# An attention layer with a three-cycle coupled feed-forward: the third cycle computed in another form, and work of the next block moved forward

## What was changed

The third cycle's input becomes A1 + g2*(Z - g1*Y). A1 is kept in eight buffers of its own instead of the four rotating ones. Z - g1*Y overwrites Z: VectorE forms chunks 0 to 4 after the second cycle's input, and chunks 5 to 7 between the first chunks of the third cycle's input. Layer two of the next block's first cycle stands between layers three and four of this block's third cycle; all its gelus come before that. The dense pieces and their evictions are placed anew. The output steps of the block before (final_a, final_v) move to the end of the block. The diff follows; the line that declares the semaphores is left out.

```diff
@@ -154,10 +154,10 @@
     h3 = at("h3", 1024, BF16, 168192)
     th = at("th", 512, F32, 170240)
     tmp = [at("tmp%d" % i, 512, F32, 172288 + 2048 * i) for i in range(4)]
-    tmv = [at("tmv%d" % i, 512, F32, o) for i, o in enumerate((205056, 207104, 30720))]
+    tmv = [at("tmv%d" % i, 512, F32, o) for i, o in enumerate((207104, 30720))]
+    A1 = [at("A1%d" % i, 512, F32, o) for i, o in enumerate(
+        (18944, 20992, 23040, 25088, 27136, 61440, 63488, 205056))]
     G = [at("G%d" % i, 1536, F32, 49152 + 6144 * i) for i in range(2)]
-    al2 = at("al2", 512, F32, 61440)
-    be2 = at("be2", 512, F32, 63488)
     sL = [at("sL%d" % i, 1024, F32, 180480 + 4096 * i) for i in range(3)]
     oT = [at("oT%d" % i, 1024, F32, 192768 + 4096 * i) for i in range(3)]
@@ -411,7 +411,6 @@
             q = 3 * n
             f = [IDX[("YZ"[i // 8], n + 1, i % 8)] for i in range(16)] if n + 1 < NB else []
             if n > 0:
-                layer2(q, range(8))
                 for i in f[0:1]:
                     dense(i)
                 layer3(q)
@@ -433,28 +432,43 @@
                 dense(f[4])
                 dense(f[5])
                 f = f[6:]
-            layer2(q + 1, range(0, 4))
+            layer2(q + 1, range(0, 2))
             for i in f[0:1]:
                 dense(i)
-            layer2(q + 1, range(4, 8))
+            layer2(q + 1, range(2, 5))
             for i in f[1:2]:
                 dense(i)
-            layer3(q + 1)
+            layer2(q + 1, range(5, 8))
             for i in f[2:3]:
                 dense(i)
+            layer3(q + 1)
+            for i in f[3:4]:
+                dense(i)
             layer4(q + 1)
-            gap = 4 if n > 0 else 2
-            for i in f[3:3 + gap]:
+            for i in f[4:6]:
                 dense(i)
-            f = f[3 + gap:]
-            for j in range(4):
+            f = f[6:]
+            for j in range(3):
                 layer2(q + 2, range(2 * j, 2 * j + 2))
                 for i in f[j:j + 1]:
                     dense(i)
-            for i in f[4:5]:
-                dense(i)
+            if n > 0:
+                layer2(q + 2, range(6, 7))
+                for i in f[3:4]:
+                    dense(i)
+                layer2(q + 2, range(7, 8))
+                for i in f[4:5]:
+                    dense(i)
+            else:
+                layer2(q + 2, range(6, 8))
+                dense(f[3])
             layer3(q + 2)
+            if n + 1 < NB:
+                layer2(q + 3, range(8))
             layer4(q + 2)
+            if n > 0:
+                for i in f[5:6]:
+                    dense(i)
     def scalar_program(a):
@@ -530,8 +544,8 @@
             a.wait_ge(sA, u + 1)
             if q >= 2:
                 a.wait_ge(sL2, q - 1)
-            a.activation(h1[q % 2][:, k * 512:(k + 1) * 512], tmp[k % 4][:, :],
-                         AF.Gelu, bias=pk[:, B1C + k:B1C + k + 1]).then_inc(sHB, 1)
+            src = A1[k] if c == 1 else tmp[k % 4]
+            a.activation(h1[q % 2][:, k * 512:(k + 1) * 512], src[:, :], AF.Gelu, bias=pk[:, B1C + k:B1C + k + 1]).then_inc(sHB, 1)
         def gelu2(q):
             a.wait_ge(sL2, q + 1)
@@ -601,7 +615,7 @@
             q = 3 * n
             f = [IDX[("YZ"[i // 8], n + 1, i % 8)] for i in range(16)] if n + 1 < NB else []
             prev = [4 * (n - 1) + i for i in range(4)] if n > 0 else []
-            gelu2(q)
+            more = n + 1 < NB
             if n > 0:
                 for i in f[0:1]:
                     evict(i)
@@ -609,13 +623,9 @@
                 for i in f[1:2]:
                     evict(i)
                 tanh(q)
-                for i in f[2:3]:
-                    evict(i)
-                gelu_next(q + 1, 0)
-                for i in f[3:4]:
-                    evict(i)
-                f = f[4:]
+                f = f[2:]
             else:
+                gelu2(q)
                 evict(f[1])
                 gelu3(q)
                 evict(f[2])
@@ -627,59 +637,83 @@
                 tanh(q)
                 a.wait_ge(sGP, 3)
                 a.activation(gth[:, :], TB[:, 0:2], AF.Tanh, bias=cc[:, 1:2], scale=0.5).then_inc(sGA, 1)
-                evict(f[4])
-                gelu_next(q + 1, 0)
-                evict(f[5])
-                f = f[6:]
-            for k in range(1, 6):
-                gelu_next(q + 1, k)
+                f = f[4:]
+            gelu_next(q + 1, 0)
             for i in f[0:1]:
+                evict(i)
+            gelu_next(q + 1, 1)
+            for i in f[1:2]:
+                evict(i)
+            gelu_next(q + 1, 2)
+            gelu_next(q + 1, 3)
+            for i in f[2:3]:
+                evict(i)
+            gelu_next(q + 1, 4)
+            gelu_next(q + 1, 5)
+            for i in f[3:4]:
                 evict(i)
             gelu_next(q + 1, 6)
             gelu_next(q + 1, 7)
             gelu2(q + 1)
-            for j in prev[0:1]:
+            for i in f[4:5]:
+                evict(i)
+            gelu3(q + 1)
+            for i in f[5:6]:
+                evict(i)
+            tanh(q + 1)
+            if more:
+                gelu_first(n + 1, 0)
+                gelu_first(n + 1, 1)
+            for i in f[6:7]:
+                evict(i)
+            gelu_next(q + 2, 0)
+            if more:
+                gelu_first(n + 1, 2)
+            for i in f[7:8]:
+                evict(i)
+            f = f[8:]
+            gelu_next(q + 2, 1)
+            if more:
+                gelu_first(n + 1, 3)
+            gelu_next(q + 2, 2)
+            if more:
+                gelu_first(n + 1, 4)
+            for i in f[0:1]:
+                evict(i)
+            gelu_next(q + 2, 3)
+            if more:
+                gelu_first(n + 1, 5)
+            gelu_next(q + 2, 4)
+            if more:
+                gelu_first(n + 1, 6)
+            for i in f[1:2]:
+                evict(i)
+            gelu_next(q + 2, 5)
+            if more:
+                gelu_first(n + 1, 7)
+            for i in f[2:3]:
+                evict(i)
+            gelu_next(q + 2, 6)
+            if n > 0:
+                for i in f[3:4]:
+                    evict(i)
+                f = f[4:]
+            else:
+                f = f[3:]
+            gelu_next(q + 2, 7)
+            gelu2(q + 2)
+            for i in f[0:1]:
+                evict(i)
+            gelu3(q + 2)
+            for j in prev[0:3]:
+                final_a(j)
+            if more:
+                gelu2(q + 3)
+            tanh(q + 2)
+            for j in prev[3:4]:
                 final_a(j)
             for i in f[1:2]:
                 evict(i)
-            gelu3(q + 1)
-            for i in f[2:3]:
-                evict(i)
-            tanh(q + 1)
-            gap = 4 if n > 0 else 2
-            g, f = f[3:3 + gap], f[3 + gap:]
-            for j in prev[1:2]:
-                final_a(j)
-            for i in g[0:1]:
-                evict(i)
-            for j in prev[2:3]:
-                final_a(j)
-            for i in g[1:-1]:
-                evict(i)
-            gelu_next(q + 2, 0)
-            gelu_next(q + 2, 1)
-            if gap > 1:
-                for i in g[-1:]:
-                    evict(i)
-            for k in range(2, 8):
-                if n + 1 < NB and k % 2 == 0:
-                    gelu_first(n + 1, k // 2 - 1)
-                gelu_next(q + 2, k)
-                if k % 2 == 1:
-                    for i in f[k // 2 - 1: k // 2]:
-                        evict(i)
-            for i in f[3:4]:
-                evict(i)
-            gelu2(q + 2)
-            for i in f[4:5]:
-                evict(i)
-            for j in prev[3:4]:
-                final_a(j)
-            gelu3(q + 2)
-            tanh(q + 2)
-            if n + 1 < NB:
-                for k in range(3, 8):
-                    gelu_first(n + 1, k)
         for i in range(4):
             final_a(4 * (NB - 1) + i)
@@ -754,48 +788,53 @@
         def cycle_two(n):
             g1 = G[n % 2][:, 0:512]
             y, z = yY[n % 2], zZ[n % 2]
-            u0 = 16 * n
             v.wait_ge(sG, 3 * n + 1)
             v.wait_ge(sEV, EVN[IDX[("Z", n, 7)]])
+            if n >= 1:
+                v.wait_ge(sHB, 16 * n)
             for k in range(9):
                 if k < 8:
-                    if u0 + k >= 4:
-                        v.wait_ge(sHB, u0 + k - 3)
+                    if k >= 4:
+                        v.wait_ge(sA, 16 * n + k - 3)
                     v.tensor_tensor(tmp[k % 4][:, :], z[:, k * 512:(k + 1) * 512], g1, ALU.mult).then_inc(sM, 1)
                 if k >= 1:
                     v.wait_ge(sM, 16 * n + k)
-                    v.tensor_tensor(tmp[(k - 1) % 4][:, :], tmp[(k - 1) % 4][:, :],
+                    v.tensor_tensor(A1[k - 1][:, :], tmp[(k - 1) % 4][:, :],
                                     y[:, (k - 1) * 512:k * 512], ALU.add).then_inc(sA, 1)
+        def second_product(n, ks):
```

(58 more changed lines are left out.)

## What the kernel has to compute

```python
# attention over the 16 heads of each token, then
x = layernorm(x + attn(x) @ Wfc.T)
out = x
gf = global_net(mean of x over the sequence)
for _ in range(3):
    tf = coupling_net(out)            # 1024 -> 1024 -> 512 -> 256 -> 1, gelu between, sigmoid last
    g = 0.1 + adaptive_range * (0.7 * gf + 0.3 * tf - 0.5) * 2.0
    o_r, o_i, p_r, p_i = split(out, 4)
    out = out + g * concat([p_r, -p_i, -o_r, o_i])
x = layernorm(x + out)
```

## The kernel as it stood

| | |
|---|---|
| median of 3 runs | 1357.05 us (1353.82 to 1360.72) |
| profiled execution: its own time | 1356.57 us |
| profiled execution: span of the slowest core | 1355.0 us (all cores 1340.4 to 1355.0) |
| TensorE busy | 1131.5 us (84%) |
| ScalarE busy | 780.1 us (58%) |
| VectorE busy | 666.5 us (49%) |
| the 24 tanh of the three cycles in 8 blocks | first at 834.6 us, last at 1325.9 us |

### Its profile

One profiled execution on the slowest core, in us unless ns is written; L12 is line 12 of the kernel. 1 busy time (PEld: TensorE's weight loads), 2 busy tenths in 40 slices (PEclk: granted clock), 3 DMA queues, 4 the chain that ended last, 5 costly groups with the idle time before them and its releaser, 6 DMA issues.

```text
span 1355.0 us, 22013 instructions; the slowest of 8 cores (1340.4 to 1355.0 us)
## 1 busy us (share of the span) xinstructions
PE 1131.5 (84%) x5914; PEld 545.7 (40%) x5914; DVE 666.5 (49%) x1176; ACT 780.1 (58%) x2065; POOL 119.5 (9%) x381
## 2 busy tenths in 40 slices
PE   1287999999989999999996869898989899899760
PEld 0133554545545555555543434333333333333210
DVE  0001465656656566566564654436354454637372
ACT  0023666666666666666753565567666666667553
POOL 1000000000000000000010000030303021121201
PEclk9688999999999999999997989999999999999875
DMA  9957546556465564655787112032314224120214
GB/s 164 168 74 123 95 104 127 114 141 115 113 139 119 138 109 118 143 118 130 138 170 175 63 48 56 0 79 75 100 60 110 72 84 108 49 94 32 94 46 157
DMA packets 181142, 140.91 MB, mean 104 GB/s; under 512 B 117128, under 2 KB 154248, under 8 KB 179088
## 3 DMA queue, kind: packets, MB, share of 16 engines
q1 hardware_dynamic: 178080, 117.57, 35.7%
q0 software_dynamic: 2944, 21.92, 9.9%
HBM read 94.24 MB, written 50.38 MB: 107 GB/s over the span
## 4 chain that ended last, share of the span: by engine, by line
PE 49%; DVE 14%; ACT 13%; issue 12%; DMA 10%; DVEq 1%; ACTq 0%; POOL 0%; POOLq 0%; SPq 0%
PE D L318 29%; DMA v_scr<-Vs 7%; PE S L340 6%; ACT Pe L467 4%; PE S L237 3%; PE T L340 3%; PE AV L340 3%; ACT h L541 2%; DVE nm L693 2%; DMA wv<-wv 2%; DVE Pn L703 2%; DVE st L729 2%; PE T L250 2%; DVE s L723 2%; ACT h L549 1%
## 5 line engine op out<-in xcount | busy, mean ns | idle before, releaser
L467 ACT ACTIVATE Pe<-S,nm 128x128 bf16<-128x128 f32 x512 | 180.9, 366 | 116.3 <-DVE nm L693 115.1
L318 PE MATMUL D<-xT,w 128*128 128x512 bf16 x768 | 186.9, 381 | 0.1
L318 PE MATMUL D<-wv,xT 128*128 128x512 bf16 x512 | 126.7, 396 | 54.0 <-DMA wv<-wv 28.0
L693 DVE TENSOR_REDUCE nm<-S 128x4 f32<-128x512 f32 x128 | 87.9, 687 | 146.3 <-PE S L237 145.5
L340 PE MATMUL S<-h,w 128*128 128x512 bf16 x384 | 121.3, 399 | 37.4 <-ACT h L533 37.4
L237 PE MATMUL S<-KX,QX 72*128 72x128 bf16 x512 | 137.8, 403 | 6.3 <-DMA KX<-Ks 6.3
L500 ACT ACTIVATE PT<-T 128x512 bf16<-128x512 bf16 x128 | 76.4, 597 | 111.8 <-PE T L250 110.1
L318 PE MATMUL D<-wfc,attT 128*128 128x512 bf16 x512 | 124.2, 387 | 9.1 <-DVE attT L712 8.8
L533 ACT ACTIVATE h<-tmp,pk_sb 128x512 bf16<-128x512 f32 x128 | 90.6, 720 | 67.4 <-DVE tmp L797 38.5
L318 PE MATMUL D<-xT,wq 128*128 128x512 bf16 x512 | 124.7, 390 | 4.5 <-ACT Vs L479 4.5
L318 PE MATMUL D<-xT,wk 128*128 128x512 bf16 x512 | 119.8, 379 | 0.0
(11 more groups left out here) (128 smaller groups left out, 1664.9 us busy)
## 6 DMA issues: line engine op xcount, KB each, us to landing
xr<-xr SPq DMA_DIRECT2D x32, 512.0 KB, 5.3
s_scr<-s SPq DMA_DIRECT2D x32, 512.0 KB, 3.6
sL<-s_scr SPq DMA_DIRECT2D x32, 512.0 KB, 5.1
out<-oT SPq DMA_DIRECT2D x32, 384.0 KB, 2.6
xT<-xT POOLq DMA_DIRECT2D x8, 1024.0 KB, 11.3
v_scr<-Vs SPq DMA_DIRECT2D x32, 256.0 KB
V<-v_scr SPq DMA_DIRECT2D x128, 64.0 KB
QX<-Qs SPq DMA_DIRECT2D x32, 256.0 KB, 5.7
```

Source lines behind the costliest of these rows:

```text
L318: mm = te.matmul(out, l, r, start=(k == 0), stop=(k == 7))
L467: ins = a.activation(Pe[u % 3][:, g * 128:(g + 1) * 128], S[u % 2][:, g * 128:(g + 1) * 128], AF.Exp, bias=nm[:, j:j + 1], scale=1.0, accu ...
L693: v.tensor_reduce(nm[:, j:j + 4], S[u % 2][:, :].rearrange("p (g t) -> p g t", g=4), AX.X, ALU.max, negate=True).then_inc(sNM, 1)
```

## Expected

TensorE was taken to set the pace, a block at about 64.1 us. About 6 us come and 3.7 go, 2.3 a block, 14 over six or seven blocks; 1357 + 14 + 2 gives 1373 us, range 1349 to 1388.

## Measured

Slower: a run takes 2.3% more time than it did.

The changed kernel takes 1389.23 us (median of 4 runs, 1387.59 to 1390.8) against 1355.43 us for the kernel before in the same comparison. The ratio is 1.0229, 95% interval 1.0202 to 1.0256: it is slower by 2.3%. The two medians differ by 33.8 us, the spans of the two profiled executions by 31.1 us (1355.0 and 1386.1 us). In some runs the cores of a die show a lower granted clock and the time is some per cent longer; the medians and ratios in this text are over the runs without that.

What follows compares the result with a forecast made beforehand.

Steps and rivals of the forecast that it cites:

- the order on ScalarE in the third cycle: Third cycle: pieces evicted right before the gelu TensorE wants next; 3 us for two waits, about 1.3 us for milder cases.
- 3 us for two such waits: Third cycle: twice an eviction and gelu with no other matmuls between make TensorE wait, 1.5 us each.
- 1.3 us for milder ones: Third cycle: two milder cases of evictions ahead of wanted gelus add about 1.3 us.
- Layer two of the next block ahead of layer four: Third cycle: layer two of the next block covers the gelus before layer four, saving about 2.5 us a block.
- The second cycle: Second cycle: three dense pieces instead of two among the chunks, VectorE no longer waits for gelus; saves 1.2 us.
- VectorE's spacing in the third cycle: Third cycle's first chunks: less dense cover and leftover products between chunks; waits of 4 us against 1.5 before.
- four operations, 2.4 us, apart: Third cycle: chunks one to three come 2.4 us apart on VectorE, at 0.6 us an operation.
- about 6: Total of waits the change adds in the third cycle, in us a block, against 3.7 saved.
- The end of the kernel: Last block: 4 us for three output steps before the last tanh, less 2 for the shorter third cycle; adds 2 us.
- a shorter third cycle: Last block: the third cycle is shorter, taking 2 us off the 4 us for output steps.
- The rival: VectorE's head start and covered layer four outweigh the waits, evictions hidden: 2 to 3 us saved, 1340 us; faster, chance 0.22.
- head start: Third cycle: VectorE's first chunk comes after three operations (1.81 us) instead of 5.3 us after g's start.

Runs made afterwards that it cites:

- all three edits: Changed kernel with third-cycle evictions one gelu later, all second products first, and the last block's output steps early: 1337.4 us, ratio 0.9835 to the kernel before.

## Review

### Why the prediction was right in its direction and too small

It was put at 1373 us, with a range of 1349 to 1388 us. The measured 1389.23 us is slower, as forecast, but about twice as far from the kernel before and 1.2 us above the range.

**The main cause of the measured loss is the order on ScalarE in the third cycle.** The change puts the eviction of a dense piece directly ahead of the gelu of the chunk that TensorE wants right behind that piece. ScalarE waits for the piece, evicts, applies the gelu, and TensorE waits for that: 1.50 us ahead of chunks six and seven and 0.64 us ahead of chunk five, in each of blocks 1 to 6. With these evictions put one gelu later and nothing else touched, the kernel took 1361.91 us instead of 1389.23, 27 of the 34 us of loss, and a block 62.85 us instead of 67.25. The kernel before takes 63.87 us a block. The prediction gave this 3 us for two such waits and 1.3 us for milder ones; the run gave back 4.4 us a block, so this step was right.

The Trainium skill, "Trainium Architecture — The Big Picture", section "Inside one NeuronCore", says that each engine has its own instruction stream and that engines synchronize only through semaphores. The trace agrees: TensorE stood still for 1.50 us until ScalarE's gelu was done, and ScalarE for 3.05 us until TensorE's piece was. That ScalarE does not pass over a waiting eviction, the trace shows too: the gelu's input had been ready for microseconds while it sat idle.

**Layer two of the next block ahead of layer four hides the gelus of layer three.** This was given 2.5 us a block, and the third cycle's wait of 2.45 us ahead of layer four is gone in every block with a next one. This step was right. In the six and a half blocks from 870 to 1290 us the waits of layer four's matmuls for their gelus fell from 21.3 us to none.

**The second cycle was expected to give 1.2 us.** The recorded waits in it, layer four's included, fell only from about 2.4 to 2.1 us. From tanh to tanh it grew from 20.88 to 22.04 us, but holds one dense piece more, which takes 1.72 us: a gain of 0.6 us, half of what was forecast. The prediction overlooked that here too an eviction stands ahead of a wanted gelu, with one chunk of cover: 0.64 us at chunk six.

**VectorE's spacing in the third cycle was expected to raise the waits from 1.5 to 4 us.** The trace of the changed kernel shows 1.25, 1.65 and 1.65 us where chunk three is held by VectorE, 4.55 us in place of 1.13. In four of six blocks, with some us at the lower granted clock behind chunk one, chunk three waits only 0.64 us, and for an eviction. The step that was mis-sized is "four operations, 2.4 us, apart": it took 0.6 us for each operation, but the subtraction waits for the product right ahead of it and starts 0.86 us after it, so chunks come 2.7 us apart. With all products formed ahead of the third cycle, a block took 2.15 us less and the kernel 1372.39 us.

**The sum was mis-added.** Its own terms, 2.5 us more for the spacing, 3 and 1.3 us, make 6.8 us and not "about 6". Against the 3.7 us that the second cycle and layer four were to save, that is 3.1 us a block, and the measured growth is 3.4 us. This alone would have put the forecast some 5 us higher.

**The end of the kernel was the term furthest off.** It was put at 2 us: 4 us for three output steps ahead of the last tanh, less 2 us for a shorter third cycle. From the last block's first tanh to the end it grew by 8.5 us. The part that was forecast came about as forecast: the last third cycle, from tanh to tanh, takes 27.65 us instead of 25.84, 1.8 us more. What was put at nothing is the way behind the last tanh, 36.5 us instead of 29.1. The prediction did not follow the output steps into SyncE's queue, where the last g is sent only after the store of a tile that is still being loaded: 6.7 us from g to its sending instead of 0.7.

With those output steps put back where they had stood, the way from the last gelu of layer three to the sending of g was 3.1 us again instead of 13.1, and the kernel still took 1386.58 us, no shown gain. The coefficients that the steps need now come only 24 us after the last block's first tanh instead of 0.4, and ScalarE stood still for them for 7.62 us. The change itself makes 8.5 of these us, since it brings that tanh forward. So the late place was the price of coefficients that come late.

**The rival, that head start and covered layer four would win, needed "the evictions hidden".** With the evictions hidden, all products formed early and the last block's output steps moved back, the kernel took 1337.4 us, 0.9835 of the kernel before (0.9812 to 0.9858). The rival had named 1340 us. The idea of the change was sound; the place of the evictions and that of the leftover products cost more than it gave. What the output steps add to this is not shown: in this kernel, too, TensorE stood 12.30 us in the last block behind a step that waited for its coefficients.

A block of this kernel takes 4.0 us less than in the kernel before. How much of that comes from the new form and how much from the moved layer two was not run apart; the vanished wait of 2.45 us would be the larger part. Some of it is clock: in four of six blocks of the kernel before, the granted clock fell to the lower of its two levels for a few us behind that wait (mean 0.97 over the block), and these blocks take 64.3 to 64.5 us, against 62.7 and 62.8 us for the two without. With all three edits it rounds to 1.00 in all six. An estimate from these lengths, 1.6 to 1.7 us in four of six blocks, is 1.1 us a block.

### What to carry to other kernels

On an engine that runs in program order, put an eviction behind the work that the producer needs next and not ahead of it: otherwise the two engines take turns, and each such place costs the eviction's and the next step's latency together, here 1.5 us. When fillers are spread anew on one engine, write down for each what the other engines have in front of it at that point. A step that is moved to "the end" should be followed through every queue it passes, the DMA queue included, since what stands behind it there waits for its loads and stores as well.

### What the runs showed of the hardware that was not expected

A GpSimd operation on 128x4 numbers, the first that reads the gathered g, took 0.20 us in all eight blocks of the kernel before, and VectorE was idle each time. With the output steps of the last block put back early, the same operation took 6.30 us in that block (from 1313.88 to 1320.18 us). VectorE ran products and sums with two inputs, 0.6 us apart, from 1308.59 to 1319.43 us, and a gap came only with the subtractions that wait. The changed kernel's page shows the mean of its eight (columns: busy us, mean ns, idle before and what ended it):

```profile
L947 POOL TENSOR_TENSOR ctmp<-gcol 128x4 f32<-128x4 f32 x8 | 30.1, 3765 | 397.0 <-DMA gcol<-g_scr 397.0
```

The mean hides two kinds. Four of the eight took 6.54 to 7.53 us; three took 0.35 to 0.76 us, though VectorE was as busy; the last, with VectorE idle, took 0.20 us. After the one of 0.35 us (1240.16 us) the next ones took 0.43 to 0.66 us each beside the same products and sums. So a GpSimd operation beside such a run of VectorE can be held for the whole run or only slowed; what decides is not shown.

With the output steps put back early, the held operation is a part of why the coefficients came late: 17.2 us from the first of these operations to the last, against 8.6 us before. No run held VectorE back to separate this.

The Trainium skill, "GPSIMD Engine Reference", section "1. Specifications", says that GpSimd's way to SBUF is shared with VectorE, with contention where VectorE's instruction has two SBUF inputs. The trace agrees as far as it goes, with 0.20 us in every case beside an idle VectorE and 0.35 to 7.53 us beside a busy one.

Two VectorE operations of 128x512 float32 start 0.60 us apart when neither waits for the other's result, and 0.86 us apart when the second waits for the first (1126.06 to 1126.92 us in the changed kernel).
